# Pairwise bilinear products of 32 fields in front of a small network: other pairs in batch layout, and the first chunk's fields turned by DMA and 32 x 32 squares

## The chip, the cores and the metric

One core of one Trainium2 chip. The time is device microseconds of one execution; the kernel before took 777.25 us, the median of 3 runs (777.03 to 777.96). TensorE multiplies matrices, VectorE (DVE) and ScalarE (ACT) work on whole tiles, GpSimd (POOL) issues the gathers, SyncE (SP) issues other DMAs.

## The reference

For each of 2048 samples, 32 rows are looked up, one in each of 32 tables of 64 columns. For each of the 496 pairs of fields a bilinear form with its own 64 x 64 matrix gives one number. These, with 16 dense features, go through a linear map and three dense layers:

```python
rows, cols = np.triu_indices(num_fields, k=1)
p = feat_emb[:, rows, :]
q = feat_emb[:, cols, :]
pij = jnp.einsum('bpe,dpe,bpd->bp', p, kernel, q)
return pij @ W.T + b
# then
h = jnp.concatenate([z, dense_ctx], axis=1)
h = jnp.maximum(h @ W_top1 + b_top1, 0.0)
h = jnp.maximum(h @ W_top2 + b_top2, 0.0)
y = h @ W_top3
```

## The kernel before

**Layout.** The batch is cut into four chunks of 512 samples. Fields go in pairs called doubles, 16 of them. In `emb_t` a double has its 2 x 64 columns on the 128 partitions and the 512 samples along the row: it is turned. Two linear maps in front of the first dense layer are folded into one at the start (`fold`).

**Units.** Row m of a chunk is double m against all doubles j < m, four pairs of fields for each (m, j). A *slot* is one such (m, j): eight matmuls of 64 rows by 32 columns (L777), then one product on VectorE with `emb_t[j]` (L658), and the sum over the 64 columns is done by TensorE for two slots at a time (a *quad*, `sum_quad`, L818, eight matmuls). Four slots (m, None), the *within* slots, hold the pairs inside doubles; they take VectorE four smaller products (L655). For some rows m (`BATCHED_ROWS_OF`) and four doubles j (`BATCH_DOUBLES`) the same pairs are done in batch layout: a *batched unit* (m, t) takes 128 samples t and all four doubles at once (L791); samples lie on the partitions, VectorE multiplies with `emb_first` (L669), and ScalarE sums 64 columns at a time, 16 reductions with a read of the accumulator each for one unit (L587). Its products have three buffers (`BATCH_PRODS`). A chunk has 92 slots, 32 batched units and 46 quads.

**Turning.** The four doubles of `BATCH_DOUBLES` are turned by TensorE (`turn`, L749) into a bank and copied out by ScalarE (`turn_out`, L536). In the first chunk so are all others but doubles 0 and 1, whose fields have tables of only 1000 rows and are looked up by matmuls with one-hot columns (`look_up`, L704). In later chunks the other twelve are *moved*: SyncE writes the gathered tile to memory (L446), waits, and reads it back in four pieces in which whole 32 x 32 squares have changed places (L451), in runs of 32 numbers; VectorE then turns inside the squares (`turn_squares`, L679).

**Order.** `program()` writes one list of steps for all chunks; TensorE, VectorE and ScalarE each go through it strictly in order. Batched units are put between slots at even distances: the first after slot 12, then every 2.3 slots (20 and 2.25 in the first chunk). Sums come four units after their slots, reductions two and four units after their unit. `SQUARES`, `TURNS` and `LAYERS` say after which slot a square transpose, a turn, or two outputs of the dense layers of the chunk before stand. In the first chunk a turn stands two units ahead of its row. Three pairs of PSUM banks form a ring (`RING`): slots, batched units, turns and layers take the next pair, and TensorE waits until the user three before has been read (`ring_free`). The *join* (L802), five units into the next chunk, adds the batched sums to the group of sums and waits for all of ScalarE's reductions of its chunk. At the end it comes when the last sums are done, and the last layers come behind it.

GpSimd gathers 128 rows of a field at a time (L492), eight such for a double and chunk, all doubles of a chunk in order. SyncE moves in the same order.

## Time and profile before

| | before |
|---|---|
| median of 3 runs | 777.25 us |
| profiled execution itself | 776.62 us |
| its span | 774.7 us |
| TensorE busy | 739.7 us (95%) |
| VectorE busy | 639.4 us (83%) |
| ScalarE busy | 535.7 us (69%) |
| GpSimd busy | 471.4 us (61%) |
| granted clock of TensorE, mean | 0.996 |
| instructions | 29018 |

The joins stand at 222.2, 399.8, 577.2 and 749.0 us of the span, so the first chunk with its start takes 222 us and the second and third 177.5 each. From the last join to the end are some 25 us. "Busy" counts the time in which at least one instruction of an engine runs. One unit of eight matmuls appears as 16 MATMUL records.

### The profile page before, as it was taken

How to read it: one execution, taken by the hardware profiler on the slowest of the kernel's cores; microseconds unless marked ns; L12 is line 12 of the kernel's file. 1: busy time of each engine (PE TensorE's matmuls, PEld its weight loads, DVE VectorE, ACT ScalarE, POOL GpSimd, SP SyncE). 2: the span in 40 equal slices, each digit the busy share in tenths (PEclk: the TensorE clock that was granted, in tenths of full speed). 3: DMA queues.
4: the chain of work that ended last, by engine and by line, in shares of the span. 5: the costliest groups of instructions: out<-in, count | busy, mean ns of one | idle time of the engine just before them, and what ended most of it. 6: DMA issues, size and time to landing. Idle time of an engine off the chain costs nothing.

```text
span 774.7 us, 29018 instructions
## 1 busy us (share of the span) xinstructions
PE 739.7 (95%) x11384; PEld 262.4 (34%) x11384; DVE 639.4 (83%) x612; ACT 535.7 (69%) x4163; POOL 471.4 (61%) x502
## 2 busy tenths in 40 slices
PE   4998969998999999999999999999999999999998
PEld 1332323333333332333233332333333332333333
DVE  5587859997986769999995769999995859999960
ACT  0102869989953669999932669998941669999952
POOL 6777777777777777777777777777777720000000
PEclk9999999999999999999999999999999999999999
DMA  7921111133113333431143333411333330000000
GB/s 209 387 97 30 28 29 29 30 76 63 28 45 83 82 79 73 84 83 30 29 85 82 83 82 70 90 37 28 70 83 82 79 60 3 3 2 3 3 4 0
DMA packets 115080, 49.23 MB, mean 64 GB/s; under 512 B 85432, under 2 KB 104632, under 8 KB 114432
## 3 DMA queue, kind: packets, MB, share of 16 engines
q1 hardware_dynamic: 96776, 28.33, 15.4%
q0 software_dynamic: 15872, 16.28, 9.3%
q10 hardware_dynamic: 2296, 2.77, 1.2%
q8 instruction: 89, 1.46, 0.8%
q14 instruction: 47, 0.39, 0.2%
HBM read 37.89 MB, written 9.45 MB: 61 GB/s over the span
## 4 chain that ended last, share of the span: by engine, by line
PE 63%; DVE 11%; issue 10%; POOL 10%; ACT 5%; DMA 0%; DVEq 0%; POOLq 0%
PE bilinear L777 27%; PE sums L818 14%; PE bilinear L861 11%; PE bilinear L791 10%; DVE prod L658 6%; POOL emb L492 6%; ACT batch_prod L587 4%; POOL emb_first L492 4%; DVE prod L655 3%; DVE batch_prod L669 2%; DVE emb_t L679 1%; PE bilinear L749 1%; ACT sums_sb L547 1%; PE sums L802 1%; DMA emb<-table,ids_sb 0%
## 5 line engine op out<-in xcount | busy, mean ns | idle before, releaser
L587 ACT ACTIVATE batch_prod<-batch_prod 128x64 f32<-128x64 f32 x2048 | 489.5, 244 | 34.3 <-DVE batch_prod L669 34.0
L658 DVE TENSOR_TENSOR prod<-bilinear,emb_t 128x1024 f32<-128x1024 f32 x352 | 415.1, 1213 | 77.4 <-PE bilinear L777 75.1
L492 POOL DMA_INDIRECT emb<-table,ids_sb x368 | 348.2, 946 | 115.9 <-issue 106.4
L587 ACT ACTIVATION_READ_ACCUMULATOR batch_prod<-batch_prod 128x1 f32 x2048 | 389.4, 190 | 0.0
L777 PE MATMUL bilinear<-emb_t,k_sb 64*32 64x512 f32 x5888 | 371.3, 595 | 9.7 <-DVE prod L655 4.3
L818 PE MATMUL sums<-prod,row_sel 64*32 64x512 f32 x2944 | 197.8, 592 | 2.3 <-DVE prod L658 1.8
L777 PEld LDWEIGHTS bilinear<-emb_t,k_sb 64*32 64x32 f32 x5888 | 106.8, 106 | 221.9 <-issue 135.8
L669 DVE TENSOR_TENSOR batch_prod<-bilinear,emb_first 128x1024 f32<-128x1024 f32 x128 | 155.3, 1213 | 6.9 <-PE bilinear L791 6.2
L492 POOL DMA_INDIRECT emb_first<-table,ids_sb x128 | 122.5, 957 | 38.9 <-issue 37.3
L791 PE MATMUL bilinear<-k_sb,emb_t 64*32 64x512 f32 x2048 | 137.0, 590 | 0.7 <-DVE prod L655 0.5
L818 PEld LDWEIGHTS sums<-prod,row_sel 64*32 64x32 f32 x2944 | 57.5, 107 | 104.6 <-issue 93.5
L791 PEld LDWEIGHTS bilinear<-k_sb,emb_t 64*32 64x32 f32 x2048 | 38.2, 107 | 71.4 <-issue 41.0
L536 ACT ACTIVATE emb_t<-bilinear 128x512 f32<-128x512 f32 (+1 forms) x22 | 15.6, 710 | 62.4 <-PE bilinear L749 57.4
L861 PE MATMUL bilinear<-sums_sb,w_comb_sb 128*128 128x512 f32 x128 | 56.7, 597 | 0.0
L568 ACT ACTIVATE h_sb<-bilinear,b_comb_sb 128x512 f32<-128x512 f32 x16 | 11.0, 687 | 61.2 <-PE bilinear L861 61.2
L655 DVE TENSOR_TENSOR prod<-bilinear,emb_t 64x512 f32<-64x512 f32 x64 | 44.1, 688 | 1.6 <-PE bilinear L777 0.5
L861 PEld LDWEIGHTS bilinear<-sums_sb,w_comb_sb 128*128 128x128 f32 x128 | 23.7, 190 | 32.3 <-issue 29.5
L547 ACT ACTIVATE sums_sb<-sums 128x512 f32<-128x512 f32 x16 | 8.7, 595 | 32.0 <-PE sums L802 24.6
L679 DVE STREAM_TRANSPOSE emb_t<-emb 128x512 f32<-128x512 f32 x36 | 25.2, 699 | 5.1 <-DMA emb<-moved 4.9
L861 PE MATMUL bilinear<-h_sb,w_sb 128*128 128x512 f32 x64 | 28.4, 597 | 0.0
L704 PE MATMUL bilinear<-prod,batch_prod 125*32 125x512 f32 x128 | 16.7, 635 | 10.0 <-DVE prod L624 10.0
L572 ACT ACTIVATE sums_sb<-bilinear,b_sb 128x512 f32<-128x512 f32 x8 | 5.5, 687 | 26.5 <-PE bilinear L861 26.5
(34 smaller groups left out, 97.5 us busy)
## 6 DMA issues: line engine op xcount, KB each, us to landing
moved<-emb SPq DMA_DIRECT2D x36, 256.0 KB
emb<-moved SPq DMA_DIRECT2D x144, 64.0 KB
emb<-table,ids_sb POOLq DMA_INDIRECT x368, 2.4
emb_first<-table,ids_sb POOLq DMA_INDIRECT x128, 2.4
k_sb<-k_slots SPq DMA_DIRECT2D x2, 896.0 KB, 7.5
k_sb<-k_slots SPq DMA_DIRECT2D x1, 1600.0 KB
k_sb<-k_slots SPq DMA_DIRECT2D x1, 1408.0 KB, 13.8
k_sb<-k_slots SPq DMA_DIRECT2D x1, 1088.0 KB, 10.3
```

The source lines that it names most:

```text
L492: nc.gpsimd.indirect_dma_start(fields_of(i, j, t)[:, f % 2, :], None, tables[f], bass.IndirectOffsetOnAxis(ap=ids_sb[:, start + t, f:f + 1 ...
L547: nc.scalar.activation(sums_sb[:, g * HALVES + half, 0:cols(i)], sums[:, half, 0:cols(i)], ACT.Copy).then_inc(s_sums_out, 1)
L587: last = nc.scalar.activation(products, products, ACT.Copy, accum_out=batch_sums[:, t, half, row + f:row + f + 1])
L655: last = nc.vector.tensor_tensor(prod[rows, at + half, 0:n], bilinear[rows, bank + half, 0:n], emb_t[by, double, 0:n], ALU.mult)
L658: last = nc.vector.tensor_tensor(prod[:, at:at + 2, 0:n], bilinear[:, bank:bank + 2, 0:n], emb_t[:, j:j + 1, 0:n].to_broadcast([P, 2, n]), ...
L669: nc.vector.tensor_tensor(batch_prod[:, use % BATCH_PRODS, :, :], bilinear[:, bank:bank + 2, :], first.to_broadcast([P, 2, COLS]), ALU.mul ...
L679: nc.vector.transpose(emb_t[:, j, :], emb[:, at, :, :, :].rearrange("p t f e -> p (t f e)")).then_inc(s_squares, 1)
L704: last = nc.tensor.matmul(bilinear[col:col + QUARTER, bank, :], tables_sb[0:TABLE_PARTS, f, k, e:e + QUARTER], one_hot[0:TABLE_PARTS, n % ...
L777: last = nc.tensor.matmul(bilinear[col:col + QUARTER, bank + row // EMB, 0:n], k_sb[row:row + EMB, operand, col:col + QUARTER], emb_t[row: ...
L791: last = nc.tensor.matmul(bilinear[col:col + QUARTER, bank + row // EMB, :], emb_t[row:row + EMB, m, t * P + col:t * P + col + QUARTER], k ...
L818: last = nc.tensor.matmul(sums[32 * b:32 * b + 32, half, 0:n], row_sel[rows, 31 - pos:63 - pos], prod[rows, at + b, 0:n], start=pos == 0, ...
L861: last = nc.tensor.matmul(layer_bank(i, k)[0:weights.shape[1], 0:n], weights, x, start=term == 0, stop=term == LAYER_TERMS[k] - 1)
```

## The change

The batched doubles are 0 to 3 (they were 3 to 6), and the batched rows are 4, 5 and 8 to 14 (they were 7 to 14): 4 x 9 instead of 4 x 8 pairs of doubles, so 36 batched units, 88 slots and 44 quads a chunk. The look-ups serve doubles 4 and 5 instead of 0 and 1, with the same four tables. Gathers keep their order over the tables, so doubles 0 to 3 now hold what doubles 2 to 5 held. In the first chunk doubles 8 to 15 are moved by SyncE, ahead of the moves of the second chunk, and turned by squares on VectorE, three units ahead of their rows; TensorE turns only 0 to 3, 6 and 7. In later chunks doubles 0 to 3 are turned in pairs after slots 82 and 85 of the chunk before, and all squares stand in their own chunk. The dense layers of the chunk before stand after slots 7, 8, 21 and 44 (10, 21, 25 and 38). Batched units begin after slot 6 in the first chunk and slot 7 in the others.

```diff
-LOOKED_UP = 2
+LOOKED = (4, 5)
+LOOKED_UP = len(LOOKED)
 LOOKED_FIELDS = (1, 9, 12, 20)
-FIELDS = LOOKED_FIELDS + tuple(f for f in range(NUM_FIELDS) if f not in LOOKED_FIELDS)
+GATHERED_FIELDS = tuple(f for f in range(NUM_FIELDS) if f not in LOOKED_FIELDS)
+FIELDS = GATHERED_FIELDS[:2 * LOOKED[0]] + LOOKED_FIELDS + GATHERED_FIELDS[2 * LOOKED[0]:]
-BATCH_DOUBLES = range(3, 7)
+BATCH_DOUBLES = range(0, 4)
-BATCHED_ROWS_OF = range(7, 15)
+BATCHED_ROWS_OF = (4, 5) + tuple(range(8, 15))
-WITHIN_PLACES = {3: 4, 7: 21, 11: 38, 15: 90}
+WITHIN_PLACES = {3: 4, 7: 21, 11: 44, 15: 86}
+FIRST_SQUARE = 8
+SQUARED_BEFORE = 3
-TURNS_EARLY = {90: 3}
-TURNS = {6: 5}
+TURNS_EARLY = {82: 0, 85: 2}
-SQUARES_EARLY = {80: 0, 82: 1, 84: 2}
-SQUARES = {8: 7, 16: 8, 21: 9, 25: 10, 29: 11, 34: 12, 38: 13, 50: 14, 58: 15}
-LAYERS = (10, 21, 25, 38)
-FIRST_BATCH_FROM, FIRST_BATCH_EVERY = 20, 2.25
-BATCH_FROM, BATCH_EVERY = 12, 2.3
+SQUARES = {4: 4, 5: 5, 7: 6, 9: 7, 17: 8, 21: 9, 26: 10, 32: 11, 40: 12, 48: 13, 57: 14, 66: 15}
+LAYERS = (7, 8, 21, 44)
+FIRST_BATCH_FROM, FIRST_BATCH_EVERY = 6, 2.1
+BATCH_FROM, BATCH_EVERY = 7, 2.25
...
         if i == 0:
             needed = max(row_of(unit) for unit in ALL_UNITS[at:at + TURNED_BEFORE] if unit[1] == 0)
-            steps += [("turn", 0, (j, 1)) for j in range(turned, needed + 1)]
-            turned = max(turned, needed + 1)
+            steps += [("turn", 0, (j, 1)) for j in range(turned, min(needed + 1, FIRST_SQUARE)) if j not in LOOKED]
+            turned = max(turned, min(needed + 1, FIRST_SQUARE))
+            needed = max(row_of(unit) for unit in ALL_UNITS[at:at + SQUARED_BEFORE] if unit[1] == 0)
+            steps += [("squares", 0, j) for j in range(squared, needed + 1)]
+            squared = max(squared, needed + 1)
...
+def by_squares(i, j):
+
+    return j >= FIRST_SQUARE if i == 0 else j not in BATCH_DOUBLES
...
+            for j in OTHER_DOUBLES:
+                if by_squares(0, j):
+                    move(0, j)
             for i in range(NCHUNKS):
                 if i + 1 < NCHUNKS:
...
             def turn_squares(i, j):
                 at = OTHER_DOUBLES.index(j)
-                dve.wait_ge(s_moved[at], 16 * (P // SQUARE) * i)
-
-                dve.wait_ge(s_prod, (i - 1) * NSLOTS + LAST_SLOT[j] + 1)
-                if j in BATCHED_ROWS_OF:
+                dve.wait_ge(s_moved[at], 16 * (P // SQUARE) * (i + by_squares(0, j)))
+
+                if i > 0:
+                    dve.wait_ge(s_prod, (i - 1) * NSLOTS + LAST_SLOT[j] + 1)
+                if i > 0 and j in BATCHED_ROWS_OF:
...
                 if FIRST_OF_ROW[i][m] == unit:
...
+                    pe.wait_ge(s_emb_t, max(TURN_OF[i, d] for d in range(m + 1) if not by_squares(i, d)) + 1)
+                    if by_squares(i, m):
+                        pe.wait_ge(s_squares, max(SQUARES_USE[i, d] for d in range(m + 1) if by_squares(i, d)) + 1)
```

The row of `batched_row` gained an argument for the field, and the conditions on `j < LOOKED_UP` now read `j in LOOKED`; the lines of the changed kernel are 8 to 11 higher than those before.

TensorE at the start of the program, before: behind the look-ups (L704) and the fold (L714, L719) come turns (L749) and slots (L777).

```order
L719 MATMUL sums<-h_sb 128x512 x4
L749 MATMUL bilinear<-ident,emb 128x128 x4
L777 MATMUL bilinear<-emb_t,k_sb 32x512 x16
L749 MATMUL bilinear<-ident,emb_first 128x128 x4
L777 MATMUL bilinear<-emb_t,k_sb 32x512 x32
L818 MATMUL sums<-prod,row_sel 32x512 x8
L749 MATMUL bilinear<-ident,emb_first 128x128 x4
```

The same place after the change; turns are L760, slots L785, batched units L799 and sums L826.

```order
L730 MATMUL sums<-h_sb 128x512 x4
L760 MATMUL bilinear<-ident,emb_first 128x128 x12
L785 MATMUL bilinear<-emb_t,k_sb 32x512 x16
L760 MATMUL bilinear<-ident,emb_first 128x128 x4
L785 MATMUL bilinear<-emb_t,k_sb 32x512 x32
L826 MATMUL sums<-prod,row_sel 32x512 x8
L785 MATMUL bilinear<-emb_t,k_sb 32x512 x8
L799 MATMUL bilinear<-k_sb,emb_t 32x512 x8
L826 MATMUL sums<-prod,row_sel 32x512 x8
L760 MATMUL bilinear<-ident,emb 128x128 x4
```

Three turns stand ahead of the first two slots and the fourth double's turn ahead of the third slot; before, one turn stood ahead of the first two slots, and the turn ahead of the third was that of the second gathered double. The first batched unit comes behind slot 6.

VectorE in the first chunk about its units 28 to 34, before: slots are L658, the within slot L655, batched units L669.

```order
L658 TENSOR_TENSOR prod<-bilinear,emb_t 128x1024
L655 TENSOR_TENSOR prod<-bilinear,emb_t 64x512 x4
L669 TENSOR_TENSOR batch_prod<-bilinear,emb_first 128x1024
L658 TENSOR_TENSOR prod<-bilinear,emb_t 128x1024 x3
L669 TENSOR_TENSOR batch_prod<-bilinear,emb_first 128x1024
```

After (slots L668, within L665, batched units L679, square transposes L690):

```order
L668 TENSOR_TENSOR prod<-bilinear,emb_t 128x1024
L690 STREAM_TRANSPOSE emb_t<-emb 128x512
L665 TENSOR_TENSOR prod<-bilinear,emb_t 64x512 x4
L679 TENSOR_TENSOR batch_prod<-bilinear,emb_first 128x1024
L668 TENSOR_TENSOR prod<-bilinear,emb_t 128x1024 x2
L679 TENSOR_TENSOR batch_prod<-bilinear,emb_first 128x1024
L668 TENSOR_TENSOR prod<-bilinear,emb_t 128x1024
L690 STREAM_TRANSPOSE emb_t<-emb 128x512
```

The transposes of doubles 8 and 9 stand in VectorE's own order; before there was none in the first chunk's rows.

TensorE at the end of the program, before (L791 a batched unit, L802 the join, L861 the layers):

```order
L791 MATMUL bilinear<-k_sb,emb_t 32x512 x8
L777 MATMUL bilinear<-emb_t,k_sb 32x512 x16
L818 MATMUL sums<-prod,row_sel 32x512 x8
L777 MATMUL bilinear<-emb_t,k_sb 32x512 x24
L818 MATMUL sums<-prod,row_sel 32x512 x8
L777 MATMUL bilinear<-emb_t,k_sb 32x512 x16
L818 MATMUL sums<-prod,row_sel 32x512 x24
L802 MATMUL sums<-ident,batch_sums 128x128 x8
L861 MATMUL bilinear<-sums_sb,w_comb_sb 128x512 x16
```

And after (L810 the join, L869 the layers):

```order
L799 MATMUL bilinear<-k_sb,emb_t 32x512 x8
L785 MATMUL bilinear<-emb_t,k_sb 32x512 x8
L826 MATMUL sums<-prod,row_sel 32x512 x16
L810 MATMUL sums<-ident,batch_sums 128x128 x8
L869 MATMUL bilinear<-sums_sb,w_comb_sb 128x512 x16
```

One slot stands between the last batched unit and the join, where there were seven.

## Rows read from the trace of the kernel before

**Rows 1.** Busy time by stretch, the later chunks; columns stand in the first row

```profile
core 0: us, PE busy (x) PEld busy (x) DVE busy (x) ACT busy (x) POOL busy (x), PEclk, DMA share, GB/s
...
400.90:578.30 177.40, 176.08 (x2803) 61.64 (x2805) 156.08 (x149) 131.66 (x1037) 134.01 (x142) 1.00 0.33 69
578.30:750.00 171.70, 169.37 (x2710) 60.11 (x2710) 149.13 (x140) 130.62 (x1036) 36.80 (x39) 1.00 0.14 29
```

**Rows 2.** Instructions in order, TensorE, third chunk: start, us, engine, line, what

```profile
399.77 1.09 PE L802 MATMUL sums<-ident,batch_sums 128*128 128x128 f32 x8
...
410.25 7.13 PE L861 MATMUL bilinear<-sums_sb,w_comb_sb 128*128 128x512 f32 x16
...
483.76 1.07 PE L818 MATMUL sums<-prod,row_sel 64*32 64x512 f32 x16
484.62 1.07 PE L791 MATMUL bilinear<-k_sb,emb_t 64*32 64x512 f32 x16
```

**Rows 3.** Waits, 400.9 to 578.3, ScalarE: us in total, times, longest

```profile
ACT h_sb L568 <- PE bilinear L861: 16.8, 4, 7.9
...
ACT sums_sb L547 <- PE sums L802: 8.7, 1, 8.7
...
ACT batch_prod L587 <- DVE batch_prod L669: 7.5, 4, 4.6
ACT sums_sb L572 <- PE bilinear L861: 7.0, 2, 4.2
```

**Rows 4.** Instructions in order, TensorE, first chunk

```profile
58.99 0.63 PE L749 MATMUL bilinear<-ident,emb_first 128*128 128x128 f32 x4 [0.48 <-DMA emb_first<-table,ids_sb]
...
89.06 0.63 PE L749 MATMUL bilinear<-ident,emb 128*128 128x128 f32 x4 [1.05 <-DMA emb<-table,ids_sb]
...
109.01 0.86 PE L749 MATMUL bilinear<-ident,emb 128*128 128x128 f32 x4 [4.98 <-DMA emb<-table,ids_sb]
...
183.80 1.50 PE L777 MATMUL bilinear<-emb_t,k_sb 64*32 64x512 f32 x16 [2.75 <-ACT emb_t L536]
```

**Rows 5.** TensorE by stretch in the first chunk: us, busy, granted clock, DMA

```profile
110.00:111.00 1.00, 1.00 (x16) 0.50 0.16 33
```

**Rows 6.** The chain of waits, first chunk: start, us, what

```profile
132.34 15.28 ACT batch_prod L587 x128
...
166.04 17.18 ACT batch_prod L587 x144
```

**Rows 7.** Instructions in order, VectorE, first and second chunk

```profile
195.68 0.70 DVE L679 STREAM_TRANSPOSE emb_t<-emb 128x512 f32<-128x512 f32 x1
...
207.65 2.33 DVE L658 TENSOR_TENSOR prod<-bilinear,emb_t 128x1024 f32<-128x1024 f32 x2
209.91 1.20 DVE L669 TENSOR_TENSOR batch_prod<-bilinear,emb_first 128x1024 f32<-128x1024 f32 x1
...
216.57 5.96 DVE L658 TENSOR_TENSOR prod<-bilinear,emb_t 128x1024 f32<-128x1024 f32 x5 [0.24 <-PE bilinear L777]
222.56 2.80 DVE L655 TENSOR_TENSOR prod<-bilinear,emb_t 64x512 f32<-64x512 f32 x4
...
236.44 0.71 DVE L679 STREAM_TRANSPOSE emb_t<-emb 128x512 f32<-128x512 f32 x1 [4.90 <-DMA emb<-moved]
```

**Rows 8.** Instructions in order, SyncE's DMA queue, moves of the second chunk

```profile
178.74 0.38 SPq L446 DMA_DIRECT2D moved<-emb  x1
181.33 1.90 SPq L451 DMA_DIRECT2D emb<-moved  x4
228.68 0.38 SPq L446 DMA_DIRECT2D moved<-emb  x1
```

**Rows 9.** Instructions in order, the end of the last chunk

```profile
736.89 1.23 DVE L669 TENSOR_TENSOR batch_prod<-bilinear,emb_first 128x1024 f32<-128x1024 f32 x1
...
747.95 1.09 PE L818 MATMUL sums<-prod,row_sel 64*32 64x512 f32 x16 [1.79 <-DVE prod L658]
...
750.10 1.08 ACT L547 ACTIVATE sums_sb<-sums 128x512 f32<-128x512 f32 x2 [4.88 <-PE sums L802]
```

More of the change, by code:

```diff
@@ L115 @@
 SPARE = 32 - SPARE_AT
-assert HALVES * 4 * SPARE == DENSE and BATCHED_ROWS % BATCHED_FIELDS == 0
+assert HALVES * 4 * SPARE == DENSE
 NSUMS = NGROUPS * HALVES
@@ L182, in sum_rows @@
         for c in range(2):
-            half, row = batched_row(m, c)
             for r in range(BATCHED_FIELDS):
-                rows[(NSUMS - HALVES + half) * P + row + r] = pair_index(2 * BATCH_DOUBLES[0] + r, 2 * m + c)
+                half, row = batched_row(m, c, r)
+                rows[(NSUMS - HALVES + half) * P + row] = pair_index(2 * BATCH_DOUBLES[0] + r, 2 * m + c)
     return rows
@@ L220, in program @@
 def program():
-    steps = [("turn", 0, (j, 1)) for j in range(LOOKED_UP)] + [("fold", 0, 0)]
-    turned = LOOKED_UP
+    steps = [("turn", 0, (j, 1)) for j in LOOKED] + [("fold", 0, 0)]
+    turned, squared = 0, FIRST_SQUARE
     sums, reduces = [], []
@@ L237, in program @@
                 steps.append(("squares", i, SQUARES[which]))
-            if i + 1 < NCHUNKS and which in SQUARES_EARLY:
-                steps.append(("squares", i + 1, SQUARES_EARLY[which]))
             if i + 1 < NCHUNKS and which in TURNS_EARLY:
                 steps.append(("turn", i + 1, (TURNS_EARLY[which], 2)))
-            if i > 0 and which in TURNS:
-                steps.append(("turn", i, (TURNS[which], 2)))
             if i > 0 and which in LAYERS:
@@ L390, in gathered @@
                         sum(32 * tiles for _, tiles in CHUNKS[i % 2:i + 1:2]))
-            first = CHUNKS[1][0] if j < LOOKED_UP else 0
+            first = CHUNKS[1][0] if j in LOOKED else 0
             return s_gathered[OTHER_DOUBLES.index(j)], 32 * (CHUNKS[i][0] + CHUNKS[i][1] - first)
@@ L403, in turned @@
         def turned(i, j):
-            if i == 0 and j < LOOKED_UP:
-                return s_looked_up, (j + 1) * TABLE_STEPS
-            if i > 0 and j not in BATCH_DOUBLES:
+            if i == 0 and j in LOOKED:
+                return s_looked_up, (LOOKED.index(j) + 1) * TABLE_STEPS
+            if by_squares(i, j):
                 return s_squares, SQUARES_USE[i, j] + 1
@@ L475, in _ @@
                     pool.wait_ge(s_one_hot, LOOKED_UP * TABLE_STEPS)
-                for j in range(LOOKED_UP if i == 0 else 0, DOUBLES):
+                for j in (d for d in range(DOUBLES) if i > 0 or d not in LOOKED):
                     if i == 0 and j >= LEAD_FROM:
@@ L495, in _ @@
                             ).then_inc(gathered(i, j)[0], 16)
-                    if i == 0 and j == LOOKED_UP:
+                    if i == 0 and j == 0:
                         pool.wait_ge(s_consts, 1)
@@ L867, in _ @@
                     fold()
-                elif kind == "turn" and i == 0 and which[0] < LOOKED_UP:
+                elif kind == "turn" and i == 0 and which[0] in LOOKED:
                     look_up(which[0])
```

22 lines of the change are left out of this document (8 added, 14 removed).

## The prediction, before the changed kernel was run

> **What bounds the kernel now.** I read the busy times by stretch first, then TensorE in order of time in a later chunk, then the waits of ScalarE there, then the first chunk, and last the end.
>
> In the second of the later chunks TensorE is busy 176.08 of 177.40 us, VectorE 156.08, ScalarE 131.66 [rows 1]. TensorE steps from one group of eight matmuls to the next in 484.62 - 483.76 = 0.86 us, and eight terms of the dense layers take 7.13 us [rows 2]. A chunk has 124 units (slots and batched units) and 46 sums: 170 x 0.86 = 146.2. It has 26 layer terms, 26/8 x 7.13 = 23.2, and the join and two turns, each of eight transposes, 3 x 1.09 = 3.3. That makes 172.7, so some 4.7 us of a period are short waits for VectorE. ScalarE waits a good deal, 8.7 us of it just before the join [rows 3]. So in the later chunks what TensorE issues is the time, and ScalarE is cover.
>
> The first chunk is another case: VectorE ends its last product there at 216.57 + 1.13 = 217.7 [rows 7]. Until 109 TensorE stops at the turn of each newly gathered pair of fields (58.99, 89.06, 109.01), and these come (109.01 - 89.06)/2 = 9.98 us apart [rows 4]. After that ScalarE is on the chain, with 15.28 and 17.18 us of reductions in one piece [rows 6]: its copy of a turned pair stands in its program behind its backlog. At 183.80 TensorE begins again after 2.75 us on that copy [rows 4].
>
> **The change, part by part** (a place is a unit's number in its chunk, from 0).
>
> *Sums.* 88 slots give 44 sums where there were 46: 2 x 0.86 = 1.7 us of TensorE less in each chunk.
>
> *Reductions.* 36 batched units instead of 32. 128 records of ScalarE, four batched units, take 15.28 us [rows 6], so 3.82 each and 4 x 3.82 = 15.3 us more per chunk: 131.7 + 15.3 = 147 us of 177. It fits as a total; where it does not fit comes below.
>
> *The first chunk's start.* Doubles 0 to 3 are now gathered and are the first rows. The order of gathers in time is the same, so the fourth lands 9.98 before the fifth, which TensorE met at 58.99: at 49.0. TensorE's third slot stands behind that turn. With 2.3 us for slots 2 and 3, 2.8 for the within slot [rows 7], 3.4 for the next three units, VectorE reaches place 8 at about 59.5, and there the turn of double 6 comes at 59.0 as before. So place 10 begins at 63.3. TensorE's new idle stretch from 41 to 49 costs a restart: after an idle 4.98 us its clock was granted at 0.50 (1.2 of 2.4 GHz) [rows 4, 5]. Some 1.5 us are lost there, in front of a wait that is due anyway, so I count nothing; without that cover it is 1.5.
>
> *Its middle.* Places 10 to 27 are 18 units and 6 sums, 24 x 0.86 + 0.6 for a turn (four transposes, half of 1.09) = 21.2: 84.5. There VectorE meets the first transpose by squares. Double 8 lands at 89.06 - 9.98 = 79.1. A move needs a write (178.74 to 181.33), 1.90 of issue [rows 8] and a landing; with all of it the worst case took 236.44 - 228.68 = 7.76 [rows 7, 8]. So the move lies between 4.5 and 7.8. I take 7.0, nearer to the whole one. The square is ready at 86.1: VectorE loses 1.6. Then 0.62 for it (195.68 to the next product), 2.8 and five units at 1.13 [rows 7] bring 95.2, and square 9 is ready at 96.1: 0.9. Seven units on, square 10 (99.0 + 7.0 = 106.0) costs 1.4. Square 11 is there in time; VectorE is past it at 117.5, at place 50.
>
> *Its rest.* 74 units: 72 x 1.13 + 2 x 2.8 + 4 x 0.62 = 89.5 on VectorE; on TensorE (74 + 27) x 0.86 + 2.2 = 89.1. So near each other they hold each other up; I add 3.5 (a later chunk has 4.7). ScalarE has 21 batched units, 80.2, left, and no copy of a turn is in its way between doubles 8 and 15: the stalls of [rows 6] go. End at 117.5 + 89.5 + 3.5 = 210.5, which is **7.2 us earlier** (10.7 if nothing is held up, 1 if squares are late, below).
>
> SyncE now has eight moves for the first chunk ahead of those of the second. Double 4 of the second chunk lands at 228.68 - 3 x 9.98 = 198.7 (228.68 was double 7 [rows 8]), its move is over by 206, and VectorE wants it at 218; double 5 at 216 against 219; 6 and 7 come behind the layers. Nothing, with 3 us to spare. The third chunk on has more.
>
> *Second and third chunks.* TensorE issues 1.7 less. The layers at slots 7 and 8 put two blocks of 7.13 nearly together; they are TensorE's own work wherever they stand, but VectorE starves, and row 4 and 5 transposes at slots 4 and 5 now make slot 7 wait. I put that against the three early squares that are gone: zero, between -1.5 and +1.5. New is the **join**. The last batched unit now has 6 units before the join where it had 12. The last batched product of the whole program ended at 736.89 + 1.23 = 738.1 and ScalarE went idle at 750.10 - 4.88 = 745.2 [rows 9]: 7.1 us, so 3.82 and a backlog of 3.3. With 6 units and 2 sums, 8 x 0.86 = 6.9, less the some 1.9 us by which a product trails its matmuls, 5.0 stand against 6.8: TensorE waits 1.8. Behind it in TensorE's queue is the next chunk's slot 5 on, and VectorE waits for that; while it waits VectorE catches up about 1.0 of the short waits. The turns at slots 82 and 85 give their banks back only when ScalarE's copies are through; inside the same 1.8, since a wait there lets the backlog shrink. Net -1.7 + 1.8 - 1.0 = **-0.9 each**, from -2.7 (no backlog) to +2.8 (rival 1).
>
> *Last chunk and end.* -1.7 for the sums. But here only one slot follows the last batched unit. The join could start 1.13 + 1.05 = 2.2 after its product, and ScalarE needs 3.82 + 3.3, less the 1.3 that a within slot between the last two batched units gives it back (1.13 + 2.8 + 1.13 = 5.1 against 3.82), 5.8, or 7.1 without that. So the join comes 3.6 to 4.9 later; I take 4.3. Before, ScalarE had 4.88 us of idle time there [rows 9]. Net **+2.6**.
>
> Sum: -7.2 - 2 x 0.9 + 2.6 = -6.4. The profiled execution took 776.62 us itself (span 774.70, 1.9 around it), so 770.2; against the median of the three runs, 777.25, it is **770.9**.
>
> **The rivals.**
> 1. *ScalarE becomes the bound of the later chunks* (slower). A batched unit comes every 3.25 units, with 1.125 sums: 4.375 x 0.86 = 3.76 us, and takes 3.82. Its waits for layer outputs (16.8 + 7.0) and for the first product (7.5) [rows 3] stand in its program and can't be filled. 147 + 31.3 + 2 for its DMA issues = 180.2 a period against 177.4: +2.8. With -7.2 in the first chunk, +2.8 three times and +4.3 at the end, 777.25 + 5.5 = 782.8. It decides from the point where the wait before the join is over 4.6 us (1.8 + 2.8) in each chunk. Against it: part of the 16.8 lies before the first batched unit, where there is nothing to reduce yet.
> 2. *The squares of the first chunk come late.* If a move takes 10 to 11 us, rows 8 to 12 each wait 2 more, and TensorE's clock falls with such waits [rows 4, 5]. The gain there shrinks by 6: 776.9. For it: 7.76 was measured beside gathers, which run here without a break. Against it: the 2.59 us of a write came beside gathers too.
>    The Trainium skill (DMA: Bandwidth & Descriptors, Specifications and Why small descriptors are slow) speaks against moving data in runs of 128 bytes: it asks for 512 bytes or more for line rate. By it eight more such moves would crowd the gathers, which is this rival; the 7.76 us of [rows 7, 8], which have this cost in them, speak for the forecast.
> 3. *ScalarE is never late.* Its backlog at the join goes under the longer stay before the last batched unit. Then -7.2, twice -1.7 - 1.0, and -1.7 + 1.5 at the end: -12.8, 764.5. Against it: 3.3 us of backlog with fewer reductions [rows 9].
>
> **Chances.** Forecast 0.60 (its own range 766 to 775), rival 1 0.13, rival 2 0.12, rival 3 0.15. A difference of 0.2%, 1.6 us, is about what a measurement of this kernel tells from none. Faster by more: nearly all of the forecast (0.56), rival 3, and a little of rival 2 (0.03): 0.74. Within: 0.04 + 0.09 = 0.13. Slower: rival 1, 0.13. The range that leaves out two in ten, most of rival 1 and the far end of rival 3: 763 to 779.
>
> **What would show it.** VectorE's last product of the first chunk at about 210 (208 to 213), and three waits of 1 to 2 us for squares between 84 and 107. TensorE idle from 41 to 49. No piece of ScalarE over 15 us on the chain in the first chunk. Joins some 176.5 us apart, with TensorE waiting 1 to 3 us for ScalarE right before them, and ScalarE's 8.7 us gone. At the end a wait of 3.5 to 5 us before the last join. Wrong: if VectorE ends the first chunk after 215, if a period is over 178, or if ScalarE's reductions are done before the last join.

## The result

| | before | after |
|---|---|---|
| median | 777.03 us (5 runs, 776.23 to 777.96) | 781.02 us (5 runs, 779.83 to 781.46) |
| profiled execution, its span | 776.62, 774.7 us | 781.13, 779.3 us |
| TensorE, VectorE, ScalarE busy | 739.7, 639.4, 535.7 us | 733.5, 640.5, 590.3 us |
| granted clock of TensorE, mean | 0.996 | 0.987 |
| the four joins and the end of the span | 222.2, 399.8, 577.2, 749.0, 774.7 | 216.6, 395.8, 574.8, 750.8, 779.3 |

The ratio is 1.0047 (95% interval 1.0037 to 1.0058): the changed kernel is slower by half a per cent. 770.9 us had been forecast, within 763 to 779. The median before is 777.03 us here and 777.25 ahead of the prediction, for two runs were added to the three. From join to join the changes are -5.6 us in the first chunk, +1.6 and +1.5 in the second and third, +4.3 in the last one and +2.8 from the last join to the end: +4.6 in sum, the difference of the spans.

### The profile page after: what moved, and what is told of

It reads as the page before. It is cut to its first block, busy times and chain, and to the rows that moved or that the text cites. A ratio compares the mean times of both kernels' runs of the same rounds, so it can differ in the third digit from the quotient of the medians.

```text
span 779.3 us, 29248 instructions
## 1 busy us (share of the span) xinstructions
PE 733.5 (94%) x11224; PEld 261.1 (34%) x11224; DVE 640.5 (82%) x620; ACT 590.3 (76%) x4667; POOL 471.8 (61%) x502
## 3 DMA queue, kind: packets, MB, share of 16 engines
q10 hardware_dynamic: 2296, 2.77, 1.2%
## 4 chain that ended last, share of the span: by engine, by line
PE 53%; ACT 22%; POOL 9%; issue 8%; DVE 7%; DMA 1%; SPq 0%; DVEq 0%; POOLq 0%
PE bilinear L785 21%; ACT batch_prod L597 21%; PE bilinear L869 11%; PE sums L826 11%; PE bilinear L799 8%; POOL emb L502 5%; POOL emb_first L502 4%; DVE prod L668 3%; DVE prod L665 2%; DVE batch_prod L679 1%; ACT sums_sb L557 1%; PE sums L810 1%; DVE emb_t L690 1%; ACT emb_t L546 1%; PE bilinear L760 0%
## 5 line engine op out<-in xcount | busy, mean ns | idle before, releaser
L597 ACT ACTIVATE batch_prod<-batch_prod 128x64 f32<-128x64 f32 x2304 | 550.3, 244 | 10.7 <-DVE batch_prod L679 10.7
L597 ACT ACTIVATION_READ_ACCUMULATOR batch_prod<-batch_prod 128x1 f32 x2304 | 439.7, 191 | 0.0
L668 DVE TENSOR_TENSOR prod<-bilinear,emb_t 128x1024 f32<-128x1024 f32 x336 | 395.1, 1211 | 42.0 <-PE bilinear L785 41.3
L785 PE MATMUL bilinear<-emb_t,k_sb 64*32 64x512 f32 x5632 | 355.8, 596 | 18.9 <-DVE prod L665 6.4
L679 DVE TENSOR_TENSOR batch_prod<-bilinear,emb_first 128x1024 f32<-128x1024 f32 x144 | 174.2, 1210 | 37.1 <-PE bilinear L799 36.9
L826 PE MATMUL sums<-prod,row_sel 64*32 64x512 f32 x2816 | 190.3, 593 | 3.1 <-DVE prod L668 2.6
L785 PEld LDWEIGHTS bilinear<-emb_t,k_sb 64*32 64x32 f32 x5632 | 102.8, 106 | 227.9 <-issue 119.0
L799 PE MATMUL bilinear<-k_sb,emb_t 64*32 64x512 f32 x2304 | 155.0, 590 | 1.2 <-DVE prod L665 0.9
L826 PEld LDWEIGHTS sums<-prod,row_sel 64*32 64x32 f32 x2816 | 55.8, 107 | 97.8 <-issue 90.7
L799 PEld LDWEIGHTS bilinear<-k_sb,emb_t 64*32 64x32 f32 x2304 | 43.9, 106 | 82.9 <-issue 43.7
L869 PE MATMUL bilinear<-sums_sb,w_comb_sb 128*128 128x512 f32 x128 | 58.8, 615 | 0.0
L665 DVE TENSOR_TENSOR prod<-bilinear,emb_t 64x512 f32<-64x512 f32 x64 | 44.1, 689 | 3.8 <-PE bilinear L785 2.8
L546 ACT ACTIVATE emb_t<-bilinear 128x512 f32<-128x512 f32 (+1 forms) x14 | 10.8, 776 | 36.7 <-PE bilinear L760 31.7
L869 PEld LDWEIGHTS bilinear<-sums_sb,w_comb_sb 128*128 128x128 f32 x128 | 24.6, 197 | 33.6 <-issue 31.4
L690 DVE STREAM_TRANSPOSE emb_t<-emb 128x512 f32<-128x512 f32 x44 | 30.8, 701 | 4.2 <-DMA emb<-moved 4.0
L869 PE MATMUL bilinear<-h_sb,w_sb 128*128 128x512 f32 x64 | 28.4, 597 | 0.0
```

The source lines that it names most:

```text
L546: nc.scalar.activation(emb_t[:, j:j + several, 0:n], bilinear[:, bank:bank + several, 0:n], ACT.Copy).then_inc(s_emb_t, 1)
L597: last = nc.scalar.activation(products, products, ACT.Copy, accum_out=batch_sums[:, t, half, row:row + 1])
L665: last = nc.vector.tensor_tensor(prod[rows, at + half, 0:n], bilinear[rows, bank + half, 0:n], emb_t[by, double, 0:n], ALU.mult)
L668: last = nc.vector.tensor_tensor(prod[:, at:at + 2, 0:n], bilinear[:, bank:bank + 2, 0:n], emb_t[:, j:j + 1, 0:n].to_broadcast([P, 2, n]), ...
L679: nc.vector.tensor_tensor(batch_prod[:, use % BATCH_PRODS, :, :], bilinear[:, bank:bank + 2, :], first.to_broadcast([P, 2, COLS]), ALU.mul ...
L690: nc.vector.transpose(emb_t[:, j, :], emb[:, at, :, :, :].rearrange("p t f e -> p (t f e)")).then_inc(s_squares, 1)
```

## The profile after, and where the time went

In the code after, slots are L785, batched units L799, sums L826, the join L810, layers L869, the turns L760 and their copies L546, the square transposes L690 and the reductions L597. The busy times of the profile after, and its chain of waits by line:

```profile
PE 733.5 (94%) x11224; PEld 261.1 (34%) x11224; DVE 640.5 (82%) x620; ACT 590.3 (76%) x4667; POOL 471.8 (61%) x502
...
PE 53%; ACT 22%; POOL 9%; issue 8%; DVE 7%; DMA 1%; SPq 0%; DVEq 0%; POOLq 0%
```

TensorE is busy 6.2 us less, and ScalarE 54.6 more. ScalarE's share of the chain is 22% where it was 5%.

**A later chunk.** TensorE in the order of time, from the end of the second chunk into the third (start, us, engine, line, what; in brackets the idle time before the row and what ended it), with one row of VectorE's; the last row is cut at the stretch's edge:

```profile
380.40 1.09 PE L785 MATMUL bilinear<-emb_t,k_sb 64*32 64x512 f32 x16 [0.85 <-ACT emb_t L546]
...
389.24 1.09 PE L785 MATMUL bilinear<-emb_t,k_sb 64*32 64x512 f32 x16 [0.55 <-DVE prod L665]
...
395.75 1.09 PE L810 MATMUL sums<-ident,batch_sums 128*128 128x128 f32 x8 [0.19 <-ACT batch_prod L597]
...
398.90 1.07 PE L785 MATMUL bilinear<-emb_t,k_sb 64*32 64x512 f32 x16
...
400.74 0.70 DVE L690 STREAM_TRANSPOSE emb_t<-emb 128x512 f32<-128x512 f32 x1
...
401.55 1.09 PE L785 MATMUL bilinear<-emb_t,k_sb 64*32 64x512 f32 x16 [1.57 <-issue]
402.57 0.70 PE L869 MATMUL bilinear<-sums_sb,w_comb_sb 128*128 128x512 f32 x1
```

A group of eight matmuls takes 0.86 us to the next, as in [rows 2]; the slot at 401.55 comes 2.65 after the one before it, so 1.8 are lost. It is slot 7, the first that reads double 5. "Issue" names no releaser, but VectorE's transpose of double 5 ends at 400.74 + 0.70 = 401.44, 0.1 before the slot that reads it. The slot at 380.40 lost 1.05 to ScalarE's copy of the turned doubles 0 and 1. The join, where I had put 1.8 us, waits 0.19. So two waits of 2.85 us together, for which I had counted nothing and 1.8, stand against the 1.7 us of sums that are gone. Gone are also the early squares, which were not free. Before, TensorE lost time where they stood, in steps too short to be shown as waits:

```profile
375.42 1.07 PE L791 MATMUL bilinear<-k_sb,emb_t 64*32 64x512 f32 x16
...
388.16 1.07 PE L818 MATMUL sums<-prod,row_sel 64*32 64x512 f32 x16
```

Thirteen groups of eight matmuls lie between these starts, 11.2 us at 0.86, and they took 12.7.

**The first chunk.** VectorE's transposes of doubles 8 to 11 and its last product, and TensorE at the slot behind its turns of the next chunk's doubles 0 and 1:

```profile
86.51 0.70 DVE L690 STREAM_TRANSPOSE emb_t<-emb 128x512 f32<-128x512 f32 x1
...
96.31 0.71 DVE L690 STREAM_TRANSPOSE emb_t<-emb 128x512 f32<-128x512 f32 x1 [0.48 <-DMA emb<-moved]
...
106.21 0.71 DVE L690 STREAM_TRANSPOSE emb_t<-emb 128x512 f32<-128x512 f32 x1 [1.30 <-DMA emb<-moved]
...
117.55 0.71 DVE L690 STREAM_TRANSPOSE emb_t<-emb 128x512 f32<-128x512 f32 x1 [0.47 <-DMA emb<-moved]
...
204.12 1.09 PE L785 MATMUL bilinear<-emb_t,k_sb 64*32 64x512 f32 x16 [1.66 <-ACT emb_t L546]
...
211.12 5.75 DVE L668 TENSOR_TENSOR prod<-bilinear,emb_t 128x1024 f32<-128x1024 f32 x5
```

VectorE was to come to double 8 at 84.5 and comes at 86.51, 2.0 us late: 0.7 of it since the fourth gathered double came to TensorE at 49.7 and not at 49.0; the rest is not taken apart. So it meets the squares later than was thought and waits 2.25 us for them, where 3.9 had been forecast. The two errors nearly cancel: it is past double 11 at 118.2, where 117.5 was said. That this fits is luck. At the end of the chunk it is 1.7 us late (the first of the five products at 211.12 ends at 212.2, where 210.5 was said), so 1.0 came after place 50. TensorE's wait at 204.12, 1.66 us for a copy of ScalarE, lies there, in front of the last slots.

**The end.** VectorE's last product, TensorE's last sums and join:

```profile
745.36 1.22 DVE L668 TENSOR_TENSOR prod<-bilinear,emb_t 128x1024 f32<-128x1024 f32 x1
...
746.63 1.96 PE L826 MATMUL sums<-prod,row_sel 64*32 64x512 f32 x16 [2.64 <-DVE prod L668]
750.75 1.97 PE L810 MATMUL sums<-ident,batch_sums 128*128 128x128 f32 x8 [2.16 <-ACT batch_prod L597]
```

TensorE by stretches of 2 us there (length, busy, granted clock, DMA share, GB/s):

```profile
744.00:746.00 2.00, 0.00 (x0) 1.00 0.00 0
746.00:748.00 2.00, 1.37 (x16) 0.61 0.00 0
748.00:750.00 2.00, 0.59 (x8) 0.50 0.00 0
...
754.00:756.00 2.00, 2.00 (x4) 0.50 0.06 16
756.00:758.00 2.00, 2.00 (x5) 0.83 0.00 0
758.00:760.00 2.00, 2.00 (x6) 1.00 0.00 0
```

The wait for the reductions is there, 2.16 us of it (3.0, had the sums before it run at full speed). New to me was what followed the two waits of 2.64 and 2.16 us: the clock was granted at 0.50 (1.2 of 2.4 GHz) until some time between 756 and 758. The last sums took 1.96 instead of 1.09, the join 1.97 instead of 1.09, and to the layers on `h_sb`, which start at 768.32, it is 15.8 us from the first layer where run 9 below needs 13.7. Before, the wait of 1.79 us in [rows 9] left the clock at 1.00:

```profile
748.00:750.00 2.00, 2.00 (x25) 1.00 0.00 0
```

## The experiments

My account after the result: (a) the first chunk gained through its squares; (b) each later chunk lost 1.6 to 1.8 us at slot 7, where double 5's square is too young; (c) ScalarE's backlog costs at the turns and before the last join; (d) the clock falls at the end. The rivals were that the batched units brought the first chunk's gain, that the layers moved up did the harm, and that ScalarE is the bound throughout.

**1. First chunk turned by TensorE again.** The changed kernel with

```diff
-FIRST_SQUARE = 8
+FIRST_SQUARE = 16
```

> Changed kernel, but doubles 8 to 15 of the first chunk are again turned by TensorE and copied by ScalarE. My account: the first chunk's gain (first join 222.2 to 216.6 us) comes from these copies no longer standing behind ScalarE's backlog, so the join goes back to 220 to 222 and the time to 785 (783 to 787), with waits of TensorE on L546 of 1 us and more in the first chunk. Rival: the gain comes from batched units that begin at slot 6 instead of 20; then the join stays at 216 to 217 and the time at 781.

Measured: 785.83 us (785.35 to 786.99), 4.8 over the changed kernel. Its first join comes at 222.81, 6.3 later. TensorE in the first chunk:

```profile
185.71 1.96 PE L785 MATMUL bilinear<-emb_t,k_sb 64*32 64x512 f32 x16 [4.07 <-ACT emb_t L546]
```

The wait of [rows 4] at 183.80 (2.75) is back, and grew, and the slot behind it takes 1.96 instead of 1.09. These two are 4.9 of the 6.3 us. So what the first chunk won needs the squares, which take ScalarE's copies out of TensorE's way; without them the rest of the change, the batched units moved up among it, brings this chunk nothing (222.81 against 222.16).

**2. Layers where they were.**

```diff
-LAYERS = (7, 8, 21, 44)
+LAYERS = (10, 21, 25, 44)
```

> Changed kernel with the dense layers after slots 10, 21, 25 and 44 instead of 7, 8, 21 and 44. My account: what a later chunk loses is the wait of slot 7 for the transpose of double 5 (1.6 to 1.8 us a chunk) and the turns' copies (1.05), and the layers' place costs nothing: 781, within 1.5. Rival: two blocks of 7.1 us nearly together starve VectorE and cost; then each of the three periods falls by 1 to 1.6 us, time 776 to 778.

Measured: 784.21 us (782.76 to 786.66), slower by 3.2. Neither expectation held: the layers moved up help. From join to join it is 183.7, 179.8 and 176.7 us against 179.2, 179.0 and 176.0, so it is the second chunk. VectorE and TensorE there:

```profile
226.21 0.71 DVE L690 STREAM_TRANSPOSE emb_t<-emb 128x512 f32<-128x512 f32 x1 [2.04 <-DMA emb<-moved]
...
227.03 1.96 PE L785 MATMUL bilinear<-emb_t,k_sb 64*32 64x512 f32 x16 [2.52 <-issue]
...
235.92 0.71 DVE L690 STREAM_TRANSPOSE emb_t<-emb 128x512 f32<-128x512 f32 x1 [3.00 <-DMA emb<-moved]
```

Doubles 6 and 7 of the second chunk land no earlier than that, since the moves come at the pace of the gathers. The layers at slots 7 and 8, 7.13 us each, are the work that TensorE does meanwhile; without them it waits 2.52 us and then runs a slot in 1.96 instead of 1.09.

**3. Squares of doubles 4 and 5 early**, for the third and fourth chunk (the second chunk's data are not there in time).

```diff
+SQUARES_EARLY = {78: 4, 80: 5}
-            if i > 0 and which in SQUARES:
+            if i > 0 and which in SQUARES and not (i > 1 and SQUARES[which] in SQUARES_EARLY.values()):
                 steps.append(("squares", i, SQUARES[which]))
+            if 0 < i < NCHUNKS - 1 and which in SQUARES_EARLY:
+                steps.append(("squares", i + 1, SQUARES_EARLY[which]))
```

> Changed kernel, but for the third and fourth chunk the square transposes of doubles 4 and 5 stand after slots 78 and 80 of the chunk before. My account: TensorE's wait of 1.6 us before slot 7 goes in these two chunks, period of the third chunk 179.0 to 177.5, time 781.0 to 778.0 (777.4 to 779). Rival 1 (the layers' place or ScalarE sets the period): no change, 781. Rival 2: the two transposes cost the same where they stand now, 1.2 us a chunk come back before the turns: 780.5.

Measured: 777.28 us (775.5 to 778.77), 3.7 less than the changed kernel. TensorE at the same place of the third chunk, with the line numbers 4 higher:

```profile
398.76 1.93 PE L789 MATMUL bilinear<-emb_t,k_sb 64*32 64x512 f32 x32
400.61 1.56 PE L873 MATMUL bilinear<-sums_sb,w_comb_sb 128*128 128x512 f32 x3
```

The two slots run into each other and into the layers. The third chunk took 177.2 us (from 179.0), the last one to its join 174.1 (from 176.0). (b) is shown, with 1.8 to 1.9 us each. The wait of 0.85 for the turned copy is gone too, at the end of the second and the third chunk. It gave nothing: the second chunk, which has only this part of the edit, took 179.3 us as before (179.2), since VectorE's two transposes stand there instead. Before the last join it now waited 3.03 us for ScalarE and not 2.16: a part of the gain was taken back there.

**4. The last chunk's batched units denser**, so that they end some five slots earlier.

```diff
     start, every = (FIRST_BATCH_FROM, FIRST_BATCH_EVERY) if i == 0 else (BATCH_FROM, BATCH_EVERY)
+    if i == NCHUNKS - 1:
+        every = 2.1
```

> Changed kernel, but in the last chunk a batched unit comes every 2.1 slots instead of 2.25, so the last one stands after slot 81 and not 86. My account: the join then waits no more for ScalarE (3.1 us), TensorE is not idle long enough to fall to half clock (2.4 us in the layers, 0.9 in the last sums), so 781.0 to 775 (774 to 776.5). Rival: the end is set by VectorE's last products, 2.9 us idle before the last sums stays and the clock falls all the same: 778 to 779.

Measured: 776.77 us (774.85 to 778.6), 4.3 less. The end of TensorE's program:

```profile
747.55 1.96 PE L828 MATMUL sums<-prod,row_sel 64*32 64x512 f32 x16 [2.09 <-DVE prod L670]
749.45 1.80 PE L812 MATMUL sums<-ident,batch_sums 128*128 128x128 f32 x8
```

And its TensorE by stretches (columns as above):

```profile
746.00:748.00 2.00, 0.45 (x8) 0.89 0.00 0
748.00:750.00 2.00, 2.00 (x19) 0.50 0.03 8
```

The join follows its sums without a wait: the end half of (c) is shown. But 2.09 us of waiting for VectorE were enough for the clock to fall in this execution, so the sums and the join are still slow. That may be why it gained a little less than was expected.

**5. TensorE kept busy at the end.** Three groups of eight matmuls into a bank that nobody reads ahead of the last sums, and three ahead of the last join.

```diff
+                if i == NCHUNKS - 1 and quad == NQUADS - 1:
+                    fill(3)
                 pe.wait_ge(s_prod, i * NSLOTS + last_slot_of_quad(quad) + 1)
...
             def join(i):
+                if i == NCHUNKS - 1:
+                    fill(3)
```

> Changed kernel with six extra groups of eight matmuls of TensorE at the end, three ahead of the last sums and three ahead of the last join, into a pair of banks that nobody reads again; they end before ScalarE's last reduction. My account: the wait for ScalarE stays (join at 750 to 751), but TensorE is not idle for long, keeps its full clock, and join and layers take 2.4 us less: 781.0 to 778.5 (777.5 to 779). Rival: the clock falls all the same, or the extra work is simply in the way: 781 to 783.

Measured: 778.7 us (777.9 to 779.29), 2.3 less.

```profile
744.45 2.81 PE L812 MATMUL bilinear<-emb_t,k_sb 64*32 64x512 f32 x48 [0.25 <-DVE prod L665]
747.05 1.07 PE L842 MATMUL sums<-prod,row_sel 64*32 64x512 f32 x16
747.91 2.79 PE L812 MATMUL bilinear<-emb_t,k_sb 64*32 64x512 f32 x48
750.98 1.09 PE L824 MATMUL sums<-ident,batch_sums 128*128 128x128 f32 x8 [0.29 <-ACT batch_prod L597]
```

L812 are the fillers. The join comes no earlier (750.98 against 750.75), for ScalarE is as late as before; but it takes 1.09 again, and from its start to the end of the span it is 25.7 us as in the kernel before, not 28.5. (d) is shown, 2.8 us of the trace.

**6. Fewer reductions.** Every ninth batched unit sums one field of its eight, so a part of the pair sums is left out.

```diff
-                for f in range(BATCHED_FIELDS):
+                for f in range(BATCHED_FIELDS if use % 9 != 8 else 1):
```

> Changed kernel in which every ninth batched unit is reduced in one field of eight only, so that part of the pair sums are left out: ScalarE has about the reductions of 32 units, VectorE and TensorE have all their work. My account: ScalarE's backlog is behind the waits for the turns' copies (1.05 us in two chunks, 1.9 in the first) and behind the last join (3.1 and 2.4 for the clock), all go, the wait of slot 7 stays: 781.0 to 772.5 (771 to 774). Rival (ScalarE is only named because it comes last; VectorE's order sets these places): under 2 us gained, 779 to 781.

Measured: 776.53 us (773.35 to 777.28), 4.5 less where 8.5 had been expected. Joins at 216.46, 394.45, 572.77 and 747.72. TensorE of it, the place of 380.40 above:

```profile
378.53 1.92 PE L785 MATMUL bilinear<-emb_t,k_sb 64*32 64x512 f32 x32
```

In the later chunks the wait for the turned copy is gone, and the second and third are shorter by 1.2 and 0.7 us. So ScalarE's load costs about 1 us in each; the waits at slot 7 stay (1.83), and at the end the wait of 2.64 for VectorE before the last sums, with the slow clock behind it (the join took 1.97). In the first chunk the wait for the copy stays as well, 1.86 us at 204.03, so this run does not test what it costs there. So "ScalarE is the bound" falls as the account of the later chunks: it stands for about a third of the lost time there, double 5's square for the rest.

**7. The kernel before, with the first chunk's squares.** The changed code with the tables of the kernel before (doubles 3 to 6 batched, its batched rows, places, layers), and `FIRST_SQUARE = 8`.

> Kernel before with one part of the change alone: doubles 8 to 15 of the first chunk moved by SyncE and turned by squares, with the old batched doubles, rows and tables. My account: there the first chunk waits for its gathers until row 10 or 11 (TensorE idle 5 us at 109); the move puts some 7 us more ahead of each of these rows, and only 6 us of waits for copies go: first join 222 to 226, time 777 to 781. Rival: the squares alone bring the first chunk's gain: join at 216 to 218, time 771 to 773.

Measured: 776.4 us (775.63 to 778.26), ratio to the kernel before 0.9997 (0.9985 to 1.0009): no change. VectorE's transposes in the first chunk:

```profile
84.83 0.71 DVE L696 STREAM_TRANSPOSE emb_t<-emb 128x512 f32<-128x512 f32 x1 [3.99 <-DMA emb<-moved]
...
95.54 0.71 DVE L696 STREAM_TRANSPOSE emb_t<-emb 128x512 f32<-128x512 f32 x1 [2.53 <-DMA emb<-moved]
...
105.67 0.71 DVE L696 STREAM_TRANSPOSE emb_t<-emb 128x512 f32<-128x512 f32 x1 [1.52 <-DMA emb<-moved]
...
115.87 0.71 DVE L696 STREAM_TRANSPOSE emb_t<-emb 128x512 f32<-128x512 f32 x1 [4.99 <-DMA emb<-moved]
```

13.0 us in four waits, against 2.25 in three in the changed kernel. With batched units only from slot 20 on there is less work ahead of double 8, and the squares are met before they land. So with run 1: neither the squares nor the rest of the change brings the first chunk's gain alone. That it is the early batched units that fill the time which a move adds to a gather fits the rows, but no run moved them alone. The Trainium skill (DMA: Bandwidth & Descriptors, Specifications) asks for 512 bytes or more in a transfer for line rate; these moves are in runs of 128. The crowding that rival 2 drew from it was not seen in the trace of the changed kernel: its three waits were 2.25 us in sum, less than the 3.9 forecast. In the traces of runs 9 and 12, with the same first chunk, TensorE once waited 2.6 us for a square there and went on slowly (two slots in 3.4 us instead of 2.0), so the margin is small.

**8. The kernel before, with the layers moved up.**

```diff
-LAYERS = (10, 21, 25, 38)
+LAYERS = (7, 8, 21, 38)
```

> Kernel before with the layers after slots 7, 8, 21 and 38 instead of 10, 21, 25 and 38. My account: in the changed kernel with the layers back it was the second chunk that lost 4.5 us, since there the layers cover waits for squares of doubles 6 and 7; the kernel before has one such wait (double 7, after slot 8), which is covered already, so no change: 776.5 within 1.5. Rival 1: earlier layers are worth 3 us anywhere: 773.5. Rival 2: two blocks nearly together starve VectorE: 779 to 781.

Measured: 779.03 us (777.74 to 782.05), ratio 1.0029 (1.0015 to 1.0042): slower by 2.2, in the range that the rival gave. Its trace doesn't show the rival's waits, though: TensorE's waits in the second and third chunk are those of the kernel before (0.8 us for L655 and 0.2 for L547 in each), and the chunks grew by 0.5, 0.9 and, the last one, 0.5 us without one. The profiled execution (span 780.1) was the slowest of the ten. 1.8 of its 5.4 us more lie in the first chunk, where nothing was changed, 1.6 of them before 34 us, and another 1.6 behind the last join:

```profile
751.71 1.09 PE L818 MATMUL sums<-prod,row_sel 64*32 64x512 f32 x16 [1.79 <-DVE prod L658]
752.73 1.72 PE L802 MATMUL sums<-ident,batch_sums 128*128 128x128 f32 x8
```

The wait is the 1.79 us of [rows 9], but here the clock was granted at 0.50 from 754 to 756, and from the join to the end it is 27.4 us instead of 25.7. The loss in the median is not this alone: the seven of its executions with a mean clock of 0.993 or more have spans of 775.9 to 777.3 us, still some 2 over the kernel before. What makes those is left open. It says only that the same edit costs where there is nothing for the layers to cover, and gains (run 2) where there is.

**9. The edits of 3 and 4 together.**

> The changed kernel with two of the edits tried alone before: the squares of doubles 4 and 5 of the third and fourth chunk stand behind slots 78 and 80 of the chunk before (alone: 781.0 to 777.3), and the batched units of the last chunk come every 2.1 slots (alone: to 776.8). My account: the first takes away the 1.6 to 1.8 us waits at slot 7, the second the wait for ScalarE before the last join; they lie at different places and add up: 781.0 - 3.7 - 4.3 = 773.0 (772 to 775), and the last join comes at about 745.5. Rival: both live off the same slack (whatever TensorE gains earlier, ScalarE's backlog takes back before the last join, where the first edit alone already showed a wait of 3.03 us): then only the larger of the two counts, 776 to 777.

Measured: **771.81 us** (771.38 to 772.77), ratio to the kernel before 0.9932 (0.992 to 0.9943): 9.2 less than the changed kernel and 5.1 less than the one before. More than the sum of 3.7 and 4.3. The end of its trace, TensorE in order and then by stretches:

```profile
744.26 1.09 PE L832 MATMUL sums<-prod,row_sel 64*32 64x512 f32 x16 [2.09 <-DVE prod L674]
745.28 1.09 PE L816 MATMUL sums<-ident,batch_sums 128*128 128x128 f32 x8
```

```profile
742.00:744.00 2.00, 0.17 (x8) 1.00 0.00 0
744.00:746.00 2.00, 1.74 (x23) 1.00 0.00 0
```

The same idle 2.09 us as in run 4, at the same place of the program, and here the clock stays at 1.00. From the join to the end it is 25.7 us. The 1.2 us by which the two edits gain more together than apart may go with this clock, for in runs 3 and 4 it fell; that is not shown, and in the profiled spans the gains simply add up (4.7 and 3.5 us apart, 8.3 together).

**10. And TensorE kept busy at the end.** Run 9 with the fillers of run 5.

> As the run with both edits, and besides it three groups of eight matmuls whose results nobody reads stand before the last sums and three before the last join, as in the run that did this alone (781.0 to 778.7). My account: what is left at the end is the clock that falls in the 2 us for which TensorE waits for VectorE's last product; kept busy there it stays up: 1.5 to 2.5 us less than the run with both edits, 771.2 (770 to 773). Rival: with the last reductions done in time the idle time is too short to cost more than the fillers do: within 0.7 us of the run with both edits.

Measured: 775.26 us (774.59 to 776.52), 3.5 *more* than run 9.

```profile
741.69 2.81 PE L818 MATMUL bilinear<-emb_t,k_sb 64*32 64x512 f32 x48 [0.84 <-DVE prod L671]
744.29 1.07 PE L848 MATMUL sums<-prod,row_sel 64*32 64x512 f32 x16
745.15 2.79 PE L818 MATMUL bilinear<-emb_t,k_sb 64*32 64x512 f32 x48
747.86 1.09 PE L830 MATMUL sums<-ident,batch_sums 128*128 128x128 f32 x8
```

In run 9 the join came 1.02 behind the sums; here it comes 3.57 behind, since the second fillers stand where nothing is waited for: 2.6 lost. The last sums start at 744.29, behind the first fillers; by run 9, where they come 169.6 after the third join, they were due at 742.9: 1.4 more. Both accounts missed that a filler is only free inside a wait. And run 9 had no slow clock for it to mend.

**11. Batched units from slot 6**, in the later chunks, on top of run 10.

```diff
-BATCH_FROM, BATCH_EVERY = 7, 2.25
+BATCH_FROM, BATCH_EVERY = 6, 2.25
```

> As the run with both edits and fillers, and the batched units of the three later chunks begin behind slot 6 instead of 7, so each of ScalarE's reductions comes one slot (0.86 to 1.1 us) earlier. My account: the wait of 0.85 us for ScalarE's copy of the turned doubles 0 and 1 (twice in the program, 1.05 us each with its surroundings) is ScalarE's backlog; one slot earlier takes most of it away: 1 to 2 us less than the run with fillers, about 769.7 (768 to 771.5). Rival: TensorE is then held up by VectorE in the same place (as in the run with fewer reductions, where waits of 0.5 to 0.8 us for products stood there), or waits earlier, at the square of double 4: no difference beyond 0.7 us.

Measured: 778.13 us (775.25 to 780.7), 2.9 more than run 10. The waits for ScalarE's copies are gone from the later chunks, as I had said; waits for VectorE's products (1.12 and 0.63 us) stand there instead. A loss was in neither expectation.

**12. The same without fillers.** Run 9 with the edit of run 11.

> The run with both edits (squares of doubles 4 and 5 early, last chunk's batched units every 2.1 slots; 771.8 us), without fillers, and with the batched units of the three later chunks from slot 6 instead of 7. With the fillers the step from 7 to 6 went from 775.3 to 778.1 in the medians, but its trace showed only 1 us more, a shorter second chunk (177.97 against 179.33 us) and a first chunk 2.3 us longer, in which nothing had been changed. Account 1: the fillers cost 1.4 + 2.6 us at the end and nothing else, and the earlier start makes the later chunks no shorter in sum; then this run takes 771.8 plus about 1 to 3, 773 to 775. Account 2: the loss of 2.8 us came from the fillers and the earlier start together at the end of the program: then this run is at 770 to 772.

Measured: 774.62 us (771.69 to 777.01), 2.8 more than run 9: the first account, and the same loss with and without fillers. Near the end of the second chunk, VectorE and TensorE:

```profile
376.25 0.71 DVE L696 STREAM_TRANSPOSE emb_t<-emb 128x512 f32<-128x512 f32 x1 [2.04 <-DMA emb<-moved]
...
378.13 1.94 PE L766 MATMUL bilinear<-ident,emb_first 128*128 128x128 f32 x8 [2.77 <-DVE prod L674]
```

This is the early square of double 5 for the third chunk. The second half of its move was issued at 372.56 (at 372.99 in run 9) and had landed at 376.25. VectorE comes for it at 374.21, 2 us too soon, and TensorE waits 2.77 us and goes on slowly (1.94 instead of 1.09). In run 9 VectorE came at 377.57 and did not wait: with a landing as long, 3.7 us, the margin was about 0.9. In run 11 this wait was 0.39. So run 12's wait explains its second chunk (181.3 against 179.3 us), and a clock that fell behind a wait of 1.78 before the last sums another 1.6 (27.4 from the join to the end); that the first also explains the wide spread of runs 11 and 12 is likely, since some executions would meet the wait and others not, but only argued from two traces.

## Why the prediction was wrong, by its own steps

The spans should have differed by -6.4 and differ by +4.6: 11.0 us missed, 1.6 in the first chunk, 2.5 in each of the next two, 4.5 in the last chunk and the end. The step that failed first is the term "layers and squares, zero", together with a clock at the end that no term had.

- *Sums, -1.7 a chunk.* TensorE's sums are busy 190.3 us after and 197.8 before, 7.5 less (6.9 by this term, four times 1.7). It held. TensorE's 6.2 us in all are another sum: the turns are 5.1 less, and the slow clock at the end adds to it.
- *First chunk, -7.2.* The direction and mechanism were right (runs 1 and 7), the size was 5.6. The waits for the squares of doubles 8 to 11 were none, 0.48, 1.30 and 0.47 us where 1.6, 0.9, 1.4 and none were forecast; the fourth gathered double came at 49.7 where 49.0 was said. That VectorE is past double 11 within 0.7 us of the forecast is two errors that cancel, 2.0 late before double 8 and 1.65 less of waits. Of "no copy of a turn is in its way between doubles 8 and 15" only the words are right: the two turns for the next chunk, at slots 82 and 85, come behind double 15, and one of them has TensorE wait 1.66. How much of the 1.7 this wait is, no run tests.
- *"Layers and squares counted zero, -1.5 to +1.5."* This is the first large miss, the term that was mis-sized. The wait at slot 7 was named and priced at nothing, against three early squares that are gone. It measured 1.6 to 1.8 us in each of three chunks (run 3: 3.7 us for two of them), above the end that I had allowed. The early squares that it was set against had cost TensorE some 1.6 us, so the setting off was not baseless; but put back in run 3 they took nothing on top, for at the same place TensorE now waits for ScalarE's copy anyway. Run 3's third chunk took 177.2 us, 0.3 less than before where 0.9 less had been forecast: so of the 2.5 us missed in a later chunk slot 7 is 1.8. And the half sentence that VectorE starves behind the layers had the wrong sign: they cover late data (run 2, 3.2 us).
- *Join wait 1.8, turns inside it.* It was the other way round: 0.19 at the join, 1.05 at the turn. A turn gives its banks back only after ScalarE's copy, so the ring puts the same backlog on TensorE some 15 us earlier. The sum of both, 1.24 (run 6: 0.7 to 1.2), is nearer to my 1.8 than either. (By its own rows the term was 2.1: it took 6.8 for the 7.1 us worked out from [rows 9].) The 1.0 that was to be caught up was not there: the short waits for the within slots (0.55) stayed.
- *Last chunk and end, +2.6.* ScalarE's late end was right in kind: 3.0 us at full clock against 3.6 to 4.9. The step that failed is what lies around it: 1.8 at slot 7 again, the wait before the last sums that grew from 1.79 to 2.64, and above all the clock, 2.8 us by run 5, for which the prediction had no term. I had priced a cold restart in the first chunk, from [rows 5], and didn't ask the same of the end, where two waits stand one behind the other in front of the only stretch of the program with no cover at all. The Trainium skill (TensorE: Matmul & The Clock Gate, HAM oscillation — how this bites in real kernels) tells of waits between pieces of work that bring the clock down, so that each next piece starts slow; the rows at 746 to 756 agree, with waits of 2.64 and 2.16 us.
- *Rival 1*, the one on the slow side, came nearest in time (782.8), and for the wrong reason: its sign to look for was a wait over 4.6 us before each join, and the wait was 0.2. Periods were at 179 and not 180.2, and run 6 puts ScalarE's part in them at about 1.
- Of what was to prove it wrong, "a period over 178" did.

## What to carry over

What an instruction costs when it is moved to just before its use is not what it cost where it stood: price the wait of its first reader, and price a burst of buffers that another engine must give back. Put early what has its data early, and know who sets the pace of the data (here the gathers, one double in 10 us): a step moved ahead of that pace costs its wait and, where TensorE waited 2.77 us for it (run 12), a slow restart. In front of the last serial stretch count the waits as a row, not each by itself, and move the producer's last work forward rather than fill the wait.
